# The order of projection, gate and later images in the small attentions of a vision tower

## What was changed

On TensorE a later image's queries, keys and values are made before the transposes of the present one. With a gate, the projection of image m - 1 follows the sums of image m, in a PSUM bank of its own; on VectorE the next image's shift (maximum and subtraction) stands before the gate for every form, and with a gate the addition comes one image later. The sums then wait for the gate's output instead of the addition, and the projection waits for the addition before.

```diff
--- before.py
+++ after.py
@@ -426,7 +426,6 @@
     per = 128 // hp
     nb = heads // per
     half = heads // 2
-    PROJ = 5 * N
     I = len(images)
     cols = lambda m: slice(images[m] * N, (images[m] + 1) * N)
     at_x = lambda t, m: t[:, cols(m)]
@@ -445,6 +444,7 @@
         psS = ps("s", [128, 2, 512])
         psT = None if over_queries else ps("t", [128, 2, 512])
         psO = ps("o", [128, 512])
+        psP = ps("p", [128, 512])[0:D, 0:N] if gate is not None else psO[0:D, 5 * N:6 * N]
         made = psQV[:, :, 0:2 * N]
         v_at = 2 * N
         v_cols = heads * hp // 2
@@ -502,7 +502,10 @@
                     pe.wait_ge(s["turned_saved"], m + 1)
                 pe.wait_ge(s["v_saved"], m + 1)
                 if m >= 1:
-                    pe.wait_ge(s["added"], m)
+                    if gate is not None:
+                        pe.wait_ge(s["out_saved"], m)
+                    else:
+                        pe.wait_ge(s["added"], m)
                 for hd in range(heads):
                     p, j = hp * (hd % per), hd // per
                     probs = z[:, m % 3, place(hd), 0:N] if over_queries else pt[:, m % 2, place(hd), :]
@@ -511,8 +514,10 @@
 
             def project(m):
                 pe.wait_ge(s["out_saved"], m + 1)
+                if gate is not None and m >= 1:
+                    pe.wait_ge(s["added"], m)
                 for j in range(nb):
-                    mm = M(psO[0:D, PROJ:PROJ + N], wo[:, j, :], ot[:, m % 2, j, :], start=(j == 0), stop=(j == nb - 1))
+                    mm = M(psP, wo[:, j, :], ot[:, m % 2, j, :], start=(j == 0), stop=(j == nb - 1))
                 mm.then_inc(s["projected"], 1)
 
             make(0)
@@ -523,14 +528,19 @@
             for m in range(I):
                 if m + 2 < I:
                     score(m + 2)
+                if m + 3 < I:
+                    make(m + 3)
                 if not over_queries:
                     turn(m)
-                if m + 3 < I:
-                    make(m + 3)
                 sum_v(m)
                 if keys_of:
                     keys_of.weigh(pe, beats[m])
-                project(m)
+                if gate is None:
+                    project(m)
+                elif m >= 1:
+                    project(m - 1)
+            if gate is not None:
+                project(I - 1)
 
         @on(nc.scalar)
         def _(act):
@@ -638,7 +648,7 @@
 
             def add(m):
                 dve.wait_ge(s["projected"], m + 1)
-                mine, fresh = at_x(h, m), psO[0:D, PROJ:PROJ + N]
+                mine, fresh = at_x(h, m), psP
                 if bo is not None:
                     V.scalar_tensor_tensor(mine, fresh, bo, mine, ALU.add, ALU.add).then_inc(s["added"], 1)
                 else:
@@ -649,16 +659,20 @@
             rotate(1)
             rotate(2)
             for m in range(I):
+                if m + 1 < I:
+                    shift(m + 1)
                 if m >= 1:
                     gated(m - 1)
-                if m + 1 < I:
-                    shift(m + 1)
                 norm(m)
                 if m + 3 < I:
                     rotate(m + 3)
-                if m >= 1:
+                if gate is None and m >= 1:
                     add(m - 1)
+                if gate is not None and m >= 2:
+                    add(m - 2)
             gated(I - 1)
+            if gate is not None:
+                add(I - 2)
             add(I - 1)
```

## What the kernel has to compute

```python
def _L3_attn_ref(node_features, ...):            # called a3: 8 heads of 32, gated
    q, k, v = split(layernorm(x) @ W_qkv.T, 3)
    gate = sigmoid(x @ W_gate.T + b_gate)
    scores = einsum('bhid,bhjd->bhij', q, k) * D ** (-0.5)
    attn = softmax(scores, axis=-1)
    out = einsum('bhij,bhid->bhjd', attn, v) * gate   # summed over the queries
    return x + out @ W_final.T + b_final

def _L3_ffn_ref(x, ...):                         # its first half is called f3_att: 4 heads of 16
    h = rmsnorm(x, ln1_w)
    q, k, v = h @ wq.T, h @ wk.T, h @ wv.T
    q = q * cos + rotate_half(q) * sin
    k = k * cos + rotate_half(k) * sin
    att = softmax(where(causal, q @ k.T / sqrt(HD), -1e30))
    x = x + (att @ v) @ wo.T
    ...
```

## Baseline

| what | us |
|---|---|
| time, median of 3 runs | 2746.67 |
| the profiled execution: time / span | 2751.31 / 2749.3 |
| PE (TensorE) / DVE (VectorE) / ACT (ScalarE) / POOL (GpSimd) busy in the span | 1785.8 / 1420.0 / 668.8 / 1150.7 |
| stretch 492 to 1882 (gathers): PE / DVE / ACT / POOL busy | 873.25 / 699.37 / 292.67 / 1073.51 |
| stretch 2399 to 2490 (a3): PE / DVE / ACT busy; granted clock | 61.87 / 58.17 / 38.79; 0.51 |
| stretch 2508 to 2596 (f3_att): PE / DVE / ACT busy; granted clock | 55.13 / 49.58 / 36.67; 0.50 |
| a3: from the scores of one image (start 2437.90) to the next (2442.69) | 4.79 |
| f3_att: from the transposes of one image (2543.63) to the next (2548.90) | 5.27 |

### Its profile

The page is one execution under the profiler, slowest core; times in us unless marked ns, Lnnn a source line. Parts: engine busy times, 40 slices in busy tenths (PEclk is TensorE's granted clock), DMA queues, the critical chain, the costliest instruction groups (busy, mean ns, idle before and its releaser), DMA issues. The chain is left out here.

```text
span 2749.3 us, 35899 instructions
## 1 busy us (share of the span) xinstructions
PE 1785.8 (65%) x13318; PEld 1399.3 (51%) x13318; DVE 1420.0 (52%) x3621; ACT 668.8 (24%) x1395; POOL 1150.7 (42%) x1157
## 2 busy tenths in 40 slices
PE   2788664287477457785365755765497685674588
PEld 1677443156355445665364755654397432353444
DVE  3444236724823741447826956322674786466544
ACT  2222023223223121332122000212200285243312
POOL 3110000677777777777777888773100000000000
PEclk9766665565565556555555555556599588755579
DMA  5200000121122112212121111220000001000000
GB/s 182 88 31 0 8 1 1 42 53 53 49 53 53 51 51 53 53 50 52 48 82 45 42 43 41 52 52 23 1 1 2 0 1 38 1 1 1 1 1 4
DMA packets 42302, 96.50 MB, mean 35 GB/s; under 512 B 20206, under 2 KB 22958, under 8 KB 40729
## 3 DMA queue, kind: packets, MB, share of 16 engines
q0 software_dynamic: 33280, 68.22, 9.5%
q1 hardware_dynamic: 5432, 23.82, 2.4%
q10 hardware_dynamic: 3425, 2.27, 0.3%
HBM read 93.97 MB, written 0.27 MB: 34 GB/s over the span
## 5 line engine op out<-in xcount | busy, mean ns | idle before, releaser
L326 POOL DMA_INDIRECT beside_got<-in_f_table,beside_idxT x1040 | 1074.5, 1033 | 476.2 <-issue 314.5
L339 PE MATMUL beside_sums<-beside_spread,beside_got 128*128 128x8 f32 x2080 | 424.5, 339 | 276.2 <-DMA beside_got<-in_f_table,beside_idxT 257.1
L339 PEld LDWEIGHTS beside_sums<-beside_spread,beside_got 128*128 128x128 f32 x2080 | 415.6, 302 | 295.0 <-issue 288.0
L351 ACT COPY beside_f_kv<-beside_sums 128x40 f32<-128x40 f32 (+2 forms) x143 | 30.1, 211 | 669.9 <-PE beside_sums L339 669.9
L1467 PE MATMUL f_edges_c<-f_edges_hot 128*104 128x260 bf16 x960 | 111.5, 280 | 30.9 <-DVE f_edges_hot L1517 30.7
L1467 PEld LDWEIGHTS f_edges_c<-f_edges_hot 128*104 128x104 bf16 x960 | 110.0, 130 | 32.5 <-DVE f_edges_hot L1517 31.5
L1944 PE MATMUL tok_c<-tok_pt,tok_xt 128*128 128x32 f32 x512 | 104.3, 386 | 10.1 <-ACT tok_pt L1983 10.1
L1944 PEld LDWEIGHTS tok_c<-tok_pt,tok_xt 128*128 128x128 f32 x512 | 103.2, 315 | 12.1 <-ACT tok_pt L1983 12.1
L1185 DVE TENSOR_TENSOR f_hist_hot_hi<-f_hist_digits,beside_digit 128x1518 bf16<-128x1518 bf16 x45 | 78.0, 1734 | 58.5 <-PE f_hist_h L1144 58.5
L1885 POOL COPY tok_xr<-images 128x512 f32<-128x512 f32 x56 | 42.5, 808 | 140.8 <-PE tok_s L1928 140.5
L1673 PE MATMUL f_gat_banks<-f_gat_z,f_gat_hp 104*32 104x260 f32 x320 | 78.1, 399 | 19.2 <-DVE f_gat_z L1763 19.2
(11 more groups left out here) (504 smaller groups left out, 3672.4 us busy)
## 6 DMA issues: line engine op xcount, KB each, us to landing
beside_got<-in_f_table,beside_idxT POOLq DMA_INDIRECT x1040
images<-in_x SPq DMA_DIRECT2D x8, 2048.0 KB
w_f_w<-in_f_w SPq DMA_DIRECT2D x1, 1536.0 KB
beside_src<-in_f_src SPq DMA_DIRECT2D x1, 1024.0 KB
beside_dst<-in_f_dst SPq DMA_DIRECT2D x1, 1024.0 KB
w_tok_wv<-in_tok_wv SPq DMA_DIRECT2D x1, 512.0 KB
w_a_wkv<-in_a_wkv ACTq DMA_DIRECT2D x1, 512.0 KB
w_f_keys<-in_f_keys ACTq DMA_DIRECT2D x1, 512.0 KB, 3.3
```

Source lines behind the costliest of these rows:

```text
L326: pool.indirect_dma_start(out=self.got[:, n % RING * BT + k, :], out_offset=None, in_=self.table, in_offset=bass.IndirectOffsetOnAxis(ap=s ...
L339: mm = self.nc.tensor.matmul(self.sums[:, (j * BT + k) * 8:(j * BT + k + 1) * 8], self.got[:, n % RING * BT + k, :], self.spread[:, (n * B ...
L351: self.nc.scalar.copy(self.kv[:, :, n * BT:(n + count) * BT], self.sums[:, 0:count * BT * 8].rearrange("p (n h) -> p h n", h=8)).then_inc( ...
```

## Forecast, written ahead of the run

The prediction took a serial loop through TensorE and VectorE to bound the gated attention, and waits for made queries and the addition to hold the roped one. Gains of 13 + 5 + 2 = 20 us gave 2727 us, within 2718 to 2738.

## Timing with the edit

The edit saved 1.2% of the run time.

The time went from 2746.9 us to 2715.56 us (median of four runs, 2705.95 to 2719.12): a ratio of 0.9877, with a 95% interval of 0.9849 to 0.9905. The profiled execution after took 2719.12 us with a span of 2717.1 us.

The account below looks back on a forecast made before the run.

Parts of the forecast that it names:

- The roped attention, forecast at 5 us: Roped attention: making ahead of the transposes starts the rotation earlier, 0.4 us of 5.3 for each of 13 images.
- the 0.4: Roped attention: the gain in us expected per image, from a period of 5.3 us.
- the serial chain that was feared: Roped attention: transposes, their copy, sums, their copy and projection stay serial, key copies before the copy of the sums.
- the 4.9 that the forecast left: Roped attention: the period in us left when the expected 0.4 is taken off 5.3.
- The gated attention, forecast at 13 us: Gated attention of 16 images: the serial loop opens, period 4.79 to 3.75 us, about 1.0 for some 14 images.
- the next bound: Gated attention: scores to copied made queries 2.34 us, plus copying queries and keys 1.24, 3.6 together before the next scores.
- a longer drain: Gated attention: a slightly longer drain, subtracted from the gain of about 1.0 us for each of some 14 images.
- The group attentions, forecast at 2 us: Second attention's first group and the last two group attentions, outside the gathers' stretch: about 2 us together.
- Absorption: Attentions beside the GpSimd gathers, 492 to 1882 us: they wait for the gathers, so their gains don't reach the end.
- The strongest way to a slower time: Roped attention: probabilities ready before the making, delaying every transpose roughly 1.3 us; 2764 us without gated gain; slower, chance 0.02.

Follow-up runs that it names:

- the gated part alone: The change with the making put back behind the transposes, so only the gated attention differs from the kernel before: 2725.69 us beside 2747.13, ratio 0.9933.

## Afterwards

### Why the prediction was wrong

The direction and the places were right: the time fell by 31.3 us where 20 were forecast, to 2715.56 us, which is below the range of 2718 to 2738. The main cause of the outcome is the two attentions over 16 images: in the traces the gated one took 17.7 us less and the roped one 12.9 us less, 30.6 together. With the gated part alone the kernel took 2725.69 us and with the making first alone 2729.79 us, beside 2747.13 us before.

**The roped attention, forecast at 5 us, is the step that failed.** The prediction took 0.4 us off a period of 5.3, because the transposes, their copy, the sums, their copy and the projection stay serial and the key copies stand in front of the copy of the sums. The mechanism was right and the size was not; no working for the 0.4 was given. Measured was 0.96 us in each of 13 intervals between images, the period falling from 5.27 to 4.31 us.

What bound this attention before is a loop, which these rows of the trace before close (start us, duration us, engine, operation, [idle before <-releaser]):

```profile
2548.90 0.51 PEld L495 LDWEIGHTS f_att_t<-tower_ident,f_att_z 65*65 65x65 f32 x4 [0.39 <-DVE f_att_z L632]
2548.90 0.70 PE L495 MATMUL f_att_t<-tower_ident,f_att_z 65*65 65x65 f32 x4
...
2549.53 1.12 PE L466 MATMUL f_att_qv<-xn,w_f_wqk 64*128 64x65 f32 x8
...
2550.92 0.49 DVE L603 TENSOR_TENSOR f_att_rp<-f_att_qv,w_f_rope 128x130 f32<-128x130 f32 x2 [2.07 <-PE f_att_qv L474]
...
2551.77 1.01 ACT L542 COPY f_keys<-f_att_q 32x65 f32<-32x65 f32 x4 [1.76 <-DVE f_att_q L606]
...
2552.80 0.21 ACT L573 COPY f_att_ot<-f_att_o 128x65 f32<-128x65 f32 x1
...
2553.69 0.42 DVE L632 TENSOR_TENSOR f_att_z<-f_att_z,f_att_stat 65x260 f32<-65x260 f32 x1
...
2554.17 0.70 PE L495 MATMUL f_att_t<-tower_ident,f_att_z 65*65 65x65 f32 x4
```

The making starts 0.63 us after the transposes it stands behind, and the rotation, for which VectorE idles 2.07 us, starts 1.39 us after the making. VectorE then goes through rotation, addition, shift and normalisation without another listed wait, and the next transposes, which wait for that normalisation (their weight load, PEld, shows the wait), start 3.25 us after the rotation. Together this is 5.27 us, the period. It was not the wait that the profile named on TensorE, 1.14 us for the addition. With the addition alone moved ahead of the rotation the sums started 1.2 us earlier and the period only went from 5.27 to 5.22 us; with the copy of the sums also moved ahead of the key copies it was 5.15. The loop stands in both. With nothing but the making moved ahead of the transposes the period was 4.31 us: the transposes are out of the loop, since they no longer wait for the probabilities.

What bounds it after the change is the serial chain that was feared, but at 4.31 us: by starts, 0.74 us from the transposes to their copy, 0.27 to the key copies, 1.03 to the copy of the sums, 0.26 to the projection, 0.41 to the next scores, 0.49 to the making and 1.11 to the next transposes. So the key copies do lie in it, as the prediction said: the sums had ended 0.38 us before their copy began, and it began 0.03 us after the last key copy. But they are no new obstacle; before the change that copy began 0.02 us after them too. The durations shown for these steps (transposes 0.70, copy 0.37, key copies 1.00, copy 0.21, projection 0.48, scores 0.70, making 0.95 and 0.43) add up to 4.84 us, near the 4.9 that the forecast left; by starts the chain is shorter, since its steps overlap: the scores show 0.70 us and the making starts 0.49 us after them. That the 0.4 came from such a sum is not on record. No run took the key copies out of the new order, so what that would give is open.

In these traces ScalarE took its copies strictly in the order of the program: with the addition moved, the sums were ready for more than 1 us, and their copy began 0.03 us after the last key copy. The Trainium skill says the same in "TensorE: Matmul & The Clock Gate", section "Architectural detail: the array is 16× 32×32, not 1× 128×128", where the queues of ScalarE and VectorE are called strict FIFO; for ScalarE the trace agrees by that 0.03 us.

**The gated attention, forecast at 13 us, had the right mechanism and was 4.7 us short.** The loop of sums, gate, shift and scores was as described, and the next bound, scores to copied keys, was put at 3.6 us from rows. The prediction then allowed 3.75 us; measured were 3.64. Thirteen intervals of 1.15 us make 15.0 us. Instead of a longer drain, 1.5 us were saved from the last scores to the norm, and about 1.1 us before the third scores, where the clock was still granted in full (the first scores took 0.66 us and not 1.13); those 1.1 us are luck and not the change, since with the late projection alone the first scores took 0.66 us too and with the whole gated part 1.13. What opened the loop is the order on VectorE: with the shift alone put before the gate the period was 3.94 us, with the late projection alone 4.79, as before. The late projection is worth 0.30 us, and only behind the other.

**The group attentions, forecast at 2 us.** The gathers do not run quite without a break, as the prediction read them: GpSimd was busy for 1073.51 of the 1390 us between the first and the last. Absorption behind them was right all the same: first to last gather took 1391.7 us against 1390.2. Outside them, from the first making to the last projection, the first group gained 0.1 us and the last window attention 1.0, and the last product-key attention took 7.2 us longer at a granted clock of 0.50 instead of 0.79.

**TensorE's clock in other stages was not forecast.** Besides those 7.2 us lost, the last experts, which the change doesn't touch, came to full clock after about 10.5 us instead of 22.0 and were 8.4 us shorter. Neither follows the order of making. From its first making to the norm behind it, the last product-key attention took 28.9 us before the change and 36.0 after; in the five other executions with the making in its old place it took 31.3, 31.3, 33.4, 35.7 and 35.7, and with the making first alone 32.4. The last experts came to full clock after 10 to 11 us also in two executions with the making in its old place, with the gated part alone and with the copy of the sums moved. What decides when the clock rises stays open. A range for one median should have held some 8 us for it.

The strongest way to a slower time was that the making would delay transposes whose probabilities were ready. After the change it does delay them, by 1.0 us: the normalisation ended at 2527.37 and the transposes behind the making began at 2528.37. But the chain in which the making now lies is still 0.96 us shorter than the loop it replaced.

### What to carry to other kernels

In a pipeline over images, look on each engine that works in program order for a step that starts the next image behind one that ends the last. Here two such swaps paid: shift before gate took 0.85 us off a period of 4.79, making before transposes 0.96 off 5.27, while a PSUM bank and a late projection gave nothing by themselves and 0.30 us behind the first swap. Price the new order by starts, from the start of one step to the start of the next, not by the durations of steps that overlap. An idle time with a named releaser is not yet the loop: follow the chain until it comes back to the instruction it began with, one image later, and see that the distances between its starts make up the period with no other wait in between. That an engine's idle time and its work add up to the period proves nothing, since they do so on every engine.

### What the runs showed of the hardware

TensorE's granted clock differed between executions for the same instructions. In the last product-key attention, whose instructions up to the third image's scores are the same in both orders, the second image's queries took 0.66 us before and 1.06 after. With only the addition moved ahead of the rotation in the roped attention, and so in the old order of making, the stretch looked as after the change (stretch, length, busy time and instructions of TensorE, its weight loads, VectorE, ScalarE and GpSimd, then the granted clock, DMA share, GB/s):

```profile
1882.70:1918.40 35.70, 29.46 (x288) 26.11 (x288) 15.19 (x28) 10.80 (x21) 0.00 (x0) 0.50 0.00 1
```

In the last experts of the kernel before, TensorE was busy for 21.07 of 22.00 us at half clock (0.50, the level of 1.2 GHz) before it rose to full, and 9.61 of 10.50 us after. And 19 runs of the kernel before lay between 2727.74 and 2755.94 us, where the first three had lain within 5.4 us of each other: a spread of 28 us, nearly the size of this change, so that periods in a trace tell more than single times.
